# Splitting two x groups on Pool in pieces of 448 columns, both ahead of its first sum of squares

**Trace summary.** How to read it: one execution, slowest core, us unless ns; L and a number is a source line. 1 busy time by engine, 2 the same in 40 slices (tenths; PEclk the granted TensorE clock), 3 DMA queues, 4 the chain that set the end, 5 groups by cost and what they waited for, 6 DMA issues and landing times.

```text
span 174.9 us, 2641 instructions
## 1 busy us (share of the span) xinstructions
PE 157.8 (90%) x880; PEld 143.8 (82%) x880; DVE 101.5 (58%) x192; ACT 82.1 (47%) x152; POOL 37.1 (21%) x30
## 2 busy tenths in 40 slices
PE   7897999966999999990999999999999999999940
PEld 7676899955999999880999999899999999899920
DVE  1659996765865435499554546286756443732253
ACT  3676982326445225760164314575634225642370
POOL 1000019950002022394001020230002102302230
PEclk9999999999999999999699999999999999999996
DMA  5899999902540502000424220205580000050006
GB/s 145 265 402 346 335 404 420 395 11 93 181 172 6 178 4 90 0 0 17 166 86 175 76 102 0 90 0 178 210 298 0 0 0 0 0 212 0 4 0 210
DMA packets 9735, 23.04 MB, mean 132 GB/s; under 512 B 1152, under 2 KB 4736, under 8 KB 9600
## 3 DMA queue, kind: packets, MB, share of 16 engines
q1 hardware_dynamic: 9728, 22.95, 36.7%
HBM read 19.27 MB, written 3.67 MB: 131 GB/s over the span
## 4 chain that ended last, share of the span: by engine, by line
PE 77%; DVE 6%; issue 4%; ACT 4%; DMA 4%; SPq 2%; DVEq 0%; ACTq 0%
PE p_logit L206 12%; PE p_logit L207 12%; PE p_logit L208 12%; PE p_aT L245 11%; PE p_ctx L206 4%; PE p_ctx L208 4%; PE p_ctx L207 4%; DMA mem_t<-memT 4%; PE p_scores L206 3%; DVE wc_lo L636 3%; PE p_scores L208 3%; PE p_scores L207 3%; PE p_probsT L234 2%; DVE q_lo L557 2%; DVE x L586 1%
## 5 line engine op out<-in xcount | busy, mean ns | idle before, releaser
L206 PE MATMUL p_logit<-x_hi,wg_hi 128*128 (+1 forms) x64 | 24.8, 388 | 0.0
L207 PE MATMUL p_logit<-x_hi,wg_lo 128*128 (+1 forms) x64 | 23.8, 372 | 0.0
L208 PE MATMUL p_logit<-x_lo,wg_hi 128*128 (+1 forms) x64 | 23.6, 369 | 0.0
L245 PEld LDWEIGHTS p_aT<-wq,mem_n 128*128 128x128 f32 x168 | 20.6, 191 | 0.5
L245 PE MATMUL p_aT<-wq,mem_n 128*128 128x112 f32 x168 | 20.8, 273 | 0.0
L532 DVE TENSOR_TENSOR mem_t_lo<-mem_t,mem_t_hi 128x752 fp32r<-128x752 f32 x16 | 18.8, 1173 | 3.4 <-ACT mem_t_hi L414 3.4
L432 ACT ACTIVATE wg<-x 128x448 f32 (+2 forms) x17 | 9.4, 557 | 24.1 <-DVE x L581 24.1
L395 ACT ACTIVATE probs<-p_scores,neg_max 112x375 f32<-112x375 f32 x13 | 7.4, 573 | 26.0 <-DVE neg_max L536 26.0
L574 DVE SCALAR_TENSOR_TENSOR wg<-wg,p_ctx 128x448 f32<-128x448 f32 (+1 forms) x17 | 10.0, 590 | 16.0 <-PE p_ctx L208 11.2
L708 POOL TENSOR_TENSOR wg<-wg 128x448 f32<-128x448 f32 x7 | 8.1, 1153 | 39.4 <-ACT wg L432 39.4
L206 PE MATMUL p_scores<-mem_t_hi,q_hi 128*112 128x376 f32 x26 | 9.6, 368 | 7.0 <-DVE q_lo L557 7.0
(11 more groups left out here) (145 smaller groups left out, 355.4 us busy)
## 6 DMA issues: line engine op xcount, KB each, us to landing
mem_n<-memN SPq DMA_DIRECT2D x16, 384.0 KB, 3.7
mem_t<-memT SPq DMA_DIRECT2D x16, 376.0 KB, 3.5
outT<-x SPq DMA_DIRECT2D x16, 224.0 KB, 2.3
x<-xT SPq DMA_DIRECT2D x3, 896.0 KB, 11.1
wg<-w_gateT SPq DMA_DIRECT2D x1, 1024.0 KB, 9.6
x<-xT SPq DMA_DIRECT2D x4, 224.0 KB, 4.0
wg<-w_gateT SPq DMA_DIRECT2D x1, 768.0 KB, 7.8
wq<-w_mem SPq DMA_DIRECT2D x4, 128.0 KB, 3.5
```

The costliest lines, as they stand in the source:

```text
L206: pe.matmul(out, w_hi, m_hi, start=first, stop=False)
L207: pe.matmul(out, w_lo, m_hi, start=False, stop=False)
L208: return pe.matmul(out, w_hi, m_lo, start=False, stop=last)
L245: mm = pe.matmul(into[:, e * N:(e + 1) * N], mem_n[0:MROWS[t], j, t * E + e * P:t * E + (e + 1) * P], probsT[0:MROWS[t], j % 2, t * N:(t + ...
```

**Old kernel.**

| what | us |
|---|---|
| median of 3 runs (176.73 to 177.77) | 176.81 |
| span of the profiled execution | 174.9 |
| PE busy | 157.8 (90%) |
| DVE busy | 101.5 (58%) |
| ACT busy | 82.1 (47%) |
| POOL busy | 37.1 (21%) |

**Task.**

```python
memory_proj = jnp.einsum('bme,de->bmd', memory, W_mem)
scores = jnp.einsum('bnd,bmd->bnm', hidden_states, memory_proj) / jnp.sqrt(jnp.float32(D))
attn = jax.nn.softmax(scores, axis=-1)
memory_context = jnp.einsum('bnm,bmd->bnd', attn, memory_proj)
gate_input = jnp.concatenate([hidden_states, memory_context], axis=-1)
gate = jax.nn.sigmoid(jnp.einsum('bnf,df->bnd', gate_input, W_gate) + b_gate)
fused = hidden_states + gate * memory_context
return _rmsnorm(fused, norm_w)      # fused * rsqrt(mean(fused^2) + 1e-6) * norm_w
```

**Change tried.** Pool copies and subtracts groups 2 and 3 chunk by chunk, 448 columns at a time, where one copy and one subtraction took 1792 columns. The split of group 3 stands ahead of `finish(0)`, where it stood behind it. The low part of a group is counted in xs_lo with its last chunk, as group 1's already is. What is computed stays the same.

```diff
             def split_x(g):
                 pool.wait_ge(ld_x[g], 16)
-                nc.gpsimd.tensor_copy(x_hi[:, g], x[:, g]).then_inc(xs_hi, 1)
-                pool.wait_ge(xs_hi, g - 1)
-                nc.gpsimd.tensor_tensor(x_lo[:, g], x[:, g], f32(x_hi[:, g]), ALU.subtract).then_inc(xs_lo, 1)
+                for k in range(KD):
+                    nc.gpsimd.tensor_copy(x_hi[:, g, k], x[:, g, k]).then_inc(xs_hi, 1)
+                    pool.wait_ge(xs_hi, KD * (g - 2) + k + 1)
+                    nc.gpsimd.tensor_tensor(x_lo[:, g, k], x[:, g, k], f32(x_hi[:, g, k]), ALU.subtract)\
+                        .then_inc(xs_lo if k == KD - 1 else x1_lo, 1)
 
             split_x(2)
...
-            finish(0)
             for g in range(3, G):
                 split_x(g)
+            finish(0)
             with pool.Fori(1, G - 1) as g:
                 finish(g)
```

**After the run.** Run time went down by 3.4%.

| kernel | median us | lowest to highest | ratio to before, 95% interval |
|---|---|---|---|
| before | 176.82 | 176.73 to 177.77 | |
| with the change | 171.2 | 169.76 to 171.44 | 0.9657 [0.9625, 0.9688] |

A forecast was written before the change was run, and what follows sets the result against it. TensorE bounds the kernel around the change, twice standing still for VectorE, which itself stands behind Pool. 176.8 less 5.9 (second pass) and 1.8 (first pass) gave 169.1 us; predicted 169.2 us, range 167.6 to 172.2 us.

The forecast's parts named there:

- That the second pass gives back 5.9 us: Second pass, first q product to first transpose: 17.00 us falls to the third pass's 11.14 us, all 5.9 us back.
- That it takes the move of group 3's split out of the pass: Second pass: the split of group 3 leaves this place altogether, which brings back the 5.9 us.
- That group 3 is ready some 25 us before it is needed: Group 3's split is ready some 25 us before use, so the order of Pool's work costs nothing there.
- That the first pass gives 1.8 us net: First pass: first score up to 3.15 us earlier, less 1.3 us for three operations that may wait for Pool's pieces.
- The way to slower: First pass: VectorE finds no gap between Pool's pieces, wc_lo ends 8 us later, total 179 us; slower by over 1%: 0.03.

The follow-up runs named there:

- the kernel with halves: Against the kernel before: order of before kept, groups 2 and 3 each split in two pieces of 896 columns; 174.86 us, ratio 0.9859.

**Why the prediction was right, and where it was wrong.**

**The main cause.** VectorE's operations whose inputs all lie in SBUF were held until the operation of Pool that they met had ended. Before the change Pool subtracted 1792 columns at a time, for 4.3 us, and in the second pass of the loop mem_t_lo, the subtraction that makes the low part of the memory, took 4.75 us instead of 0.93 us. TensorE stood still for 4.06 us for the q_lo behind it and then ran the stretch to the first transpose at a granted clock of 0.67 on average. In the changed kernel the split of group 3 has left that pass, and mem_t_lo takes 0.93 us there. In the first pass, where both splits now stand, the pieces of 448 columns hold an operation of VectorE for 0.97 us at most (mem_t_lo 1.90 instead of 0.93 us). The pieces alone, with the order of the work left as it was, gave 170.49 us (ratio 0.9639 [0.9603, 0.9676]), as much as the whole change (171.2 us, 0.9657 [0.9625, 0.9688]); the order alone, with whole groups, gave 176.41 us, ratio 0.9951. The length of the piece sets the wait: in the second pass, with the order of before, mem_t_lo takes 1.90, 2.86 and 4.75 us with pieces of 448, 896 and 1792 columns, while q_lo, with one input in PSUM, keeps its 0.61 us beside Pool. The page SBUF — State Buffer of the Trainium skill, section "Who interferes with whom", says that a VectorE instruction with two SBUF inputs contends with a GpSimd instruction that reads SBUF, over a port pair that is an exclusive lock, and that the order of issue decides which of the two blocks. The traces agree by the lengths just given, and it goes both ways in them: twice in the changed kernel VectorE kept its time and Pool's operation was longer (1.39 instead of 0.56 us, 1.68 instead of 1.15 us).

**That the second pass gives back 5.9 us: right.** From its first q product to its first transpose it took 17.00 us before and 11.13 us after, 5.87 us less. The size came from the third pass of the same kernel, which had the same work without Pool's split.

**That it takes the move of group 3's split out of the pass: wrong.** The prediction put the whole 5.9 us down to the move. The move is enough: with whole groups, moved, the stretch took 11.13 us as well. But it is not needed. With the split left in the second pass, in pieces, that stretch took 11.60 us: 5.4 of the 5.87 us came back. VectorE still waited 1.27 us there, but its chain has about a microsecond of slack in that pass (q_lo is done 1.05 us before the first score in the changed kernel). What the order adds, 0.5 us by the traces, the times do not resolve.

**What the new order costs the first pass: nothing, and only because of the pieces.** The prediction put waits in the first pass down to Pool's work going on to about 46 us with group 3. But in pieces, the first pass took 14.45 us with the new order and 14.44 us with the old one: the mem_t_lo that waited met group 2's last subtraction. With whole groups the order alone moved the first score from 42.45 us to 45.59 us and took 4.29 us in pass 1 for the 5.87 us of pass 2. This is the harm that the pieces prevent when both splits stand together. That group 3 is ready some 25 us before it is needed was misread: its last piece ended at 48.19 us, and the q product that reads it is the third pass's, at 106.98 us, 58.8 us later. The conclusion, that it is never late, holds.

**That the first pass gives 1.8 us net: wrong, it gave nothing.** From the first q product to the first transpose it took 14.42 us before and 14.45 us after. The prediction moved the first score 3.15 us earlier at best and took back 1.3 us for waits behind pieces. Two things failed, the second with the most weight.

The waits were a little larger and partly at other places. The first score started 9.34 us after the first q product, where the third pass, with no split beside it, needs 7.68 us: the waits cost 1.66 us and not 1.3 us. Of the three operations that were to wait, the first mem_t_lo did (1.90 us), but the fusion and the next mem_t_lo kept their times (0.61 us and 0.93 us). wc_lo and half_b, which the prediction had done near 35 us, were done at 35.75 us: wc_lo took 1.89 us instead of 1.29 us (as with pieces of 8 columns), and half_b, half of the gate's bias, 1.10 us instead of 0.16 us, although it writes only 4 columns. ScalarE's table load waits for half_b.

The step that failed most is that the sum has nothing for TensorE's clock behind the wait that is left in this pass. TensorE waited 1.77 us for q_lo and then ran from 41.20 to 46.30 us at a granted clock of 0.67 on average, where before it ran at 1.00. That cost 1.52 us (5.11 against 3.59 us) and ate what the earlier score had gained, 1.49 us. With Pool's pieces cut to 8 columns, so that most of the splitting is left out, the score came 7.41 us after the q product, the clock stayed at 1.00 and the whole took 167.56 us: both parts of the loss hang on Pool's pieces.

**The way to slower,** VectorE finding no gap between pieces, did not happen: Pool's next operation waited for VectorE in its turn (copies of 1.02 to 1.39 us among copies of 0.56 us), and wc_lo was done at 34.71 us.

**The time.** The measured 171.2 us lies 2 us above the 169.2 us predicted and inside the range of 167.6 to 172.2 us. The miss is the first pass: 0.36 us by the size of the waits and 1.52 us by the clock. The range had room for it, but no term for the clock, so that it held the time is in part luck. One of the four runs of the changed kernel took 169.76 us at a mean clock of 0.986, the others 171.08 to 171.44 us at 0.975 to 0.977; that this run was spared the low clock in pass 1 fits, but there is no trace of it.

**What to carry to other kernels.**

Where Pool works beside VectorE, compare the same VectorE operation with and without a Pool operation beside it in the trace: an operation that takes several times its usual length and ends about its usual length after Pool's (mem_t_lo 0.8 us after it) was waiting, though it is counted as busy. Then shorten Pool's operations rather than only moving them (170.49 us against 176.41 us here). The wait is as long as the rest of one operation, and it costs time only beyond the slack of VectorE's chain at that place, so take the slack from that place. Look also at tiny operations that others wait for, as the one on four columns here; putting them ahead of the long ones may help, which no run here tried. And where a wait of TensorE remains, ask what its clock does behind it: here that cost 1.52 us behind a wait of 1.77 us.

**What the runs showed of the hardware.**

- A VectorE operation on 4 columns (half_b), one input, all in SBUF, took 0.16 us alone, 1.10 us behind a 448 column subtraction, 1.63 us behind a copy of 1792 columns, and 2.07 us behind an 896 column subtraction. So an operation with one input is held too, and Pool's one-input copy holds as well. The page SBUF — State Buffer of the Trainium skill, section "Who interferes with whom", lists `tensor_scalar` among the operations that can take the shared pair, in their modes with two ports; the lengths just given agree.
- It works both ways: Pool's copy of 448 columns took 0.56 us alone and up to 1.39 us beside an operation of VectorE.
- TensorE's granted clock fell to its lower level (1.2 GHz of 2.4) behind a single wait of 1.77 us in the changed kernel, and again in the kernel with the pieces alone, while two waits of 1.36 and 1.64 us in the same pass before left it at 1.00. In pass 2 of the kernel with halves a wait of 1.42 us left it at 1.00 too. The matmuls over 376 columns took 0.52 us instead of 0.34 us at the low level, and the stretch to the first transpose 5.11 us instead of 3.46 us. What decides it between such close waits stays open. The page TensorE: Matmul & The Clock Gate of the Trainium skill, section "What's actually happening", has the clock depend on how busy TensorE was just before. These rows agree in that each low stretch read here came behind a wait (1.77 us here, 4.06, 4.67 and 3.49 us in the kernels with longer operations of Pool).
